# Graph network, two layers: the closing visits one step ahead of the projection, with one-hots of ten closing steps made as the stage begins

### What is the reference?

```python
edge_index = jnp.stack([src, dst])
x = _layernorm(x + _L0_gnn_ref(x, edge_index, edge_weight1, ...), axis=-1)
x = _layernorm(x + _L1_gnn_ref(x, edge_index, 6250, L1_gnn_W, L1_gnn_b), axis=-1)

def _L1_gnn_ref(entity_emb, entity_triangle_index, num_triangles, W, b):
    src_idx, dst_idx = entity_triangle_index
    msgs = entity_emb[src_idx]
    agg = jax.ops.segment_sum(msgs, dst_idx, num_segments=num_triangles)
    counts = jax.ops.segment_sum(jnp.ones((src_idx.shape[0],)), dst_idx, num_segments=num_triangles)
    agg = jnp.where(counts[:, None] > 0, agg / jnp.maximum(counts, 1.0)[:, None], agg)
    return jax.nn.relu(agg @ W.T + b)
```

### What was edited?

The one-hots of the first ten closing steps are made when the second layer begins, right after the block rows have been cleared, into seven places beside the ring region and three behind the ring. The one-hots of the last two closing steps are made in the two buffers of the main loop. TensorE multiplies the first closing step right behind the main loop, and from then on step j + 1 beside the projections of the blocks that step j - 1 made whole; VectorE adds step j + 1 beside the rows of the blocks projected before.

```diff
+        HOT_W = QT * NB
+        ring_end = ROWS_W + LATER_RING * CW
+        hot_places = [*range(BIG_W + RING0_W, BIG_W + RING0_W + 7 * HOT_W, HOT_W),
+                      *range(ring_end, ring_end + 3 * HOT_W, HOT_W)]
+        hot_ahead = [arena[:, w:w + HOT_W].rearrange("p (u n) -> p u n", u=QT) for w in hot_places]
+        MADE = len(hot_ahead)
...
             def aggregate(q, k_, beside=lambda u: None):
 
-                par = k_ % 2
+                closing = isinstance(q, int) and q >= TILE_QUADS
+                made = closing and q - TILE_QUADS < MADE
+                hot = hot_ahead[q - TILE_QUADS] if made else same1[:, (q - MADE if closing else k_) % 2, :, :]
...
-                pe.wait_ge(e[1]["hot"], q + 1)
-                if not isinstance(q, int) or q < TILE_QUADS:
+                if made:
+                    pe.wait_ge(s_ones, 3)
+                else:
+                    pe.wait_ge(e[1]["hot"], q - MADE + 1 if closing else q + 1)
+                if not closing:
                     pe.wait_ge(s_ring[k_], (q // WIDE + 1) * (16 * QT))
...
+            aggregate(TILE_QUADS, TILE_QUADS % WIDE)
             for j in range(TAIL):
                 pe.wait_ge(e[1]["acc"], QT * (TILE_QUADS + j))
...
-                if j < TAIL_QUADS:
-                    aggregate(TILE_QUADS + j, (TILE_QUADS + j) % WIDE, beside)
+                if j + 1 < TAIL_QUADS:
+                    aggregate(TILE_QUADS + j + 1, (TILE_QUADS + j + 1) % WIDE, beside)
...
+            def hots_ahead():
+                for j in range(MADE):
+                    for u in range(QT):
+                        v = (TILE_QUADS + j) * QT + u
+                        last = nc.vector.tensor_scalar(hot_ahead[j][:, u, :], nodes[:, :], vloc[:, v:v + 1],
+                                                       None, ALU.is_equal)
+                last.then_inc(s_ones, 1)
+
-            def one_hot_1(q, par):
-                if later(q, 2):
+            def one_hot_1(q, par, freed=None):
+                if freed is not None:
+                    dve.wait_ge(s["agg"], freed)
+                elif later(q, 2):
...
             def step_1(q, par):
-                if live(q + 1, QUADS):
+                if live(q + 1, TILE_QUADS):
                     one_hot_1(q + 1, 1 - par)
                 if isinstance(q, int) and q == 0:
                     clear_rows()
+                    hots_ahead()
...
+            accumulate(TILE_QUADS, 0)
             for j in range(TAIL + 1):
                 if j < TAIL:
                     counts(j)
                 before = list(whole_blocks(j - 1)) if j > 0 else []
-                if j < TAIL_QUADS:
-                    if j + 1 < TAIL_QUADS:
-                        one_hot_1(TILE_QUADS + j + 1, (j + 1) % 2)
-                    accumulate(TILE_QUADS + j, j % 2, lambda u: whole_row(before[u]) if u < len(before) else None)
+                if j < TAIL_QUADS - MADE:
+                    one_hot_1(TILE_QUADS + MADE + j, j % 2, QT * TILE_QUADS)
+                if j + 1 < TAIL_QUADS:
+                    accumulate(TILE_QUADS + j + 1, 0, lambda u: whole_row(before[u]) if u < len(before) else None)
                 else:
                     for q in before:
                         whole_row(q)
```

More of the change, by code:

```diff
@@ L207, in gnn @@
         wt = cut([H, D])
+        HOT_W = QT * NB
+        ring_end = ROWS_W + LATER_RING * CW
+        hot_places = [*range(BIG_W + RING0_W, BIG_W + RING0_W + 7 * HOT_W, HOT_W),
+                      *range(ring_end, ring_end + 3 * HOT_W, HOT_W)]
+        assert 7 * HOT_W <= (2 * TABLES + 4 + 2) * D and ring_end + 3 * HOT_W <= BIG_W + RING0_W
+        hot_ahead = [arena[:, w:w + HOT_W].rearrange("p (u n) -> p u n", u=QT) for w in hot_places]
+        MADE = len(hot_ahead)
         scr = sb("scr", [P, QT, P])
@@ L968, in aggregate @@
                         pe.wait_ge(e[1]["acc"], (q - 1) * QT + u + 1)
-                    nc.tensor.matmul(ps[0:NB, u, 0:CW], same1[:, par, u, :],
+                    nc.tensor.matmul(ps[0:NB, u, 0:CW], hot[:, u, :],
                                      ring[:, bass.ds(at[u], 1), :].rearrange("p a c -> p (a c)"),
                                      start=True, stop=True).then_inc(e[1]["agg"], 1)
-                    if not isinstance(q, int) or q < TILE_QUADS:
+                    if not closing:
                         nc.tensor.matmul(ps[:, PK, :], identh[:, :],
```

### Where does the old version spend its time?

The page is one execution under the profiler, slowest core; times in us unless marked ns, Lnnn a source line. Parts: engine busy times, 40 slices in busy tenths (PEclk is TensorE's granted clock), DMA queues, the critical chain, the costliest instruction groups (busy, mean ns, idle before and its releaser), DMA issues.

```text
span 4210.8 us, 77347 instructions
## 1 busy us (share of the span) xinstructions
PE 3191.9 (76%) x16199; PEld 2362.2 (56%) x16200; DVE 2685.7 (64%) x12039; ACT 1538.6 (37%) x2782; POOL 3009.9 (71%) x2641
## 2 busy tenths in 40 slices
PE   6777777777777777777777777879777777777776
PEld 4555666556566666556656655658544444444445
DVE  5576666666666666666666666767755555455557
ACT  1345545555555455555555555554300000000005
POOL 1568888888888888888888888761277777777763
PEclk9989899999999999999998999999888888888888
DMA  6845555555555555555555555575533333333324
GB/s 197 268 107 95 94 93 94 95 93 94 95 93 93 95 94 93 94 94 93 94 95 93 93 95 94 81 141 162 162 104 104 104 104 104 104 104 105 104 85 118
DMA packets 315269, 455.28 MB, mean 108 GB/s; under 512 B 51946, under 2 KB 255302, under 8 KB 314950
## 3 DMA queue, kind: packets, MB, share of 16 engines
q0 software_dynamic: 206400, 353.53, 43.4%
q1 hardware_dynamic: 103317, 93.80, 7.7%
q10 hardware_dynamic: 5232, 5.12, 0.5%
HBM read 296.41 MB, written 155.62 MB: 107 GB/s over the span
## 4 chain that ended last, share of the span: by engine, by line
POOL 37%; PE 21%; issue 20%; DMA 14%; DVE 6%; DVEq 1%; SPq 1%; ACT 1%; ACTq 0%; POOLq 0%
POOL sum L660 19%; POOL arena L649 16%; DMA arena<-x_tab,esrc 9%; PE ps L969 9%; DMA sum<-arena,sidx 4%; PE ps L973 3%; PE ps L923 2%; POOL arena L692 2%; PE ps L873 2%; PE ps L833 1%; DVE arena L1525 1%; PE ps L941 1%; DVE arena L1732 1%; PE ps L782 1%; PE ps L998 1%
## 5 line engine op out<-in xcount | busy, mean ns | idle before, releaser
L660 POOL DMA_INDIRECT sum<-arena,sidx x832 | 1313.1, 1578 | 291.8 <-issue 247.7
L649 POOL DMA_INDIRECT arena<-p_tab,esrc x832 | 817.3, 982 | 353.5 <-issue 245.8
L692 POOL DMA_INDIRECT arena<-x_tab,esrc x832 | 793.9, 954 | 284.1 <-issue 145.4
L969 PE MATMUL ps<-arena 128*125 x1760 | 665.7, 467 | 328.3 <-DMA arena<-x_tab,esrc 280.5
L873 PE MATMUL ps<-w,arena 128*128 128x256 f32 x3328 | 834.4, 383 | 3.9 <-ACT arena L1096 3.9
L1493 DVE TENSOR_TENSOR arena<-ps,arena 128x256 f32 x880 | 373.7, 425 | 599.4 <-DMA arena<-p_tab,esrc 471.0
L969 PEld LDWEIGHTS ps<-arena 128*125 128x125 f32 x1760 | 379.8, 226 | 591.9 <-issue 509.2
L1732 DVE TENSOR_TENSOR arena<-ps,arena 125x257 f32 x880 | 374.6, 426 | 507.3 <-PE ps L969 476.1
L873 PEld LDWEIGHTS ps<-w,arena 128*128 128x128 f32 x3328 | 567.9, 191 | 121.3 <-issue 4.9
L843 PE MATMUL ps<-ident,arena 128*128 128x128 f32 x1664 | 269.5, 314 | 478.1 <-DVE arena L1525 478.1
L833 PE MATMUL ps<-arena 128*128 128x256 f32 x1664 | 522.9, 471 | 2.0 <-ACT arena L1086 1.9
(11 more groups left out here) (190 smaller groups left out, 4052.1 us busy)
## 6 DMA issues: line engine op xcount, KB each, us to landing
arena<-loc_tab SPq DMA_DIRECT2D x220, 125.0 KB
sum<-scr POOLq DMA_DIRECT2D x20, 1280.0 KB, 9.0
arena<-sum SPq DMA_DIRECT2D x200, 128.0 KB, 2.2
arena<-p_tab,esrc POOLq DMA_INDIRECT x832, 2.8
sum<-arena,sidx POOLq DMA_INDIRECT x832
arena<-x_tab,esrc POOLq DMA_INDIRECT x832, 2.7
arena<-x_tab SPq DMA_DIRECT2D x50, 128.0 KB, 2.1
p_tab<-arena SPq DMA_DIRECT2D x25, 224.0 KB
```

Source lines behind the costliest of these rows:

```text
L649: pool.indirect_dma_start(out=ring0[:, tile % RING, :], out_offset=None, in_=p_tab[:, :], in_offset=bass.IndirectOffsetOnAxis(ap=esrc[:, t ...
L660: pool.indirect_dma_start(out=sums[u][:, :], in_=tot[:, par, u, :], in_offset=None, out_offset=bass.IndirectOffsetOnAxis(ap=sidx[:, par, u ...
L692: pool.indirect_dma_start(out=ring[:, tile % LATER_RING, 0:D], out_offset=None, in_=x1_tab[:, :], in_offset=bass.IndirectOffsetOnAxis(ap=e ...
L969: nc.tensor.matmul(ps[0:NB, u, 0:CW], same1[:, par, u, :], ring[:, bass.ds(at[u], 1), :].rearrange("p a c -> p (a c)"), start=True, stop=T ...
```

### What were the times without the change?

| | us |
|---|---|
| median of three runs (4213.93 to 4218.96) | 4215.64 |
| the profiled execution, its own time | 4212.56 |
| its span | 4210.8 |
| VectorE busy in the span | 2685.7 (64%) |
| TensorE matmul busy | 3191.9 (76%) |
| GpSimd busy | 3009.9 (71%) |
| gathers of the second layer, 832, line 692 | 793.9 |
| first gather of the second layer starts at | 3032.77 |
| first closing visit on TensorE starts at | 4089.68 |

### What did the forecast say?

VectorE was taken to set the closing stage's pace, TensorE close behind, and GpSimd's gathers the pace before it. 7.8 + 4 - 1.5 = 10.3 us less gave 4205.3 us, between 4200 and 4211.5 us.

### Did it help?

About level: a run takes 0.24% less time than it did.

The changed kernel takes 4207.44 us (median of 11 runs, 4203.06 to 4213.26) beside 4217.20 us for the kernel before (11 runs): 9.8 us less, ratio 0.9976 with a 95% interval of 0.9968 to 0.9984. Measured again beside later experiments it took 4211.11 us beside 4217.08 us, 6.0 us less, ratio 0.9982 (0.9973 to 0.9991).

A forecast was written before the change was run, and what follows sets the result against it.

The forecast's parts named there:

- The one-hots' removal: Closing stage: 36 of 44 one-hot tiles leave VectorE, 0.216 us each, so 7.8 us of 9.5 us go.
- The boundary at which TensorE waits for the last accumulation: Between closing steps: of 7.1 us in which accumulations waited for TensorE, about 4 go; the rest stays.
- 1.5 us of more waiting for x: Closing stage: rows closer together wait more for loads of x, two in flight; 2.2 us now, 1.5 us more.
- The start of the second layer: Forty one-hots made ahead cost 8.6 us there; GpSimd's gathers may be 40 us ahead of TensorE, so counted as nothing.
- The rival by which a lower TensorE clock would keep half of the gain: Closing stage: loads or a lower TensorE clock keep half the gain; likelier than 4219.2 us, no separate chance given.

### Why was the prediction right, and where its sum was not?

The main cause of the measured gain is the new order of the visits. (The closing part is what follows the start of the last gather; the closing steps alone begin at VectorE's start on the last product of the gathered steps.) In the kernel before, TensorE began a closing step only when VectorE had added all four products of the step before, and VectorE then waited for the first product, 7.1 us in all. With the visits one step ahead and nothing else changed, that wait fell to 0.7 us, and the kernel took 4210.9 us beside 4218.9 us (ratio 0.9983, 0.9974 to 0.9992). The closing steps alone shrank from 122.35 to 115.8 us, by 6.6 us; the whole change took them to 113.8 to 114.7 us in three traces. The one-hots made ahead, alone, gave nothing that can be told: 4217.4 beside 4218.9 us (ratio 0.9998, 0.9989 to 1.0006).

- The total was right: 10.3 us less was forecast and 9.8 us less measured, 4205.3 us forecast and 4207.4 us measured. Measured again the change won 6.0 us, to 4211.1 us. The traces show 7.7 to 8.5 us in the closing steps. The total was right partly by luck, because two errors cancelled.
- The one-hots' removal was counted with 36 tiles of 0.216 us, 7.8 us. This was right as work removed (VectorE's one-hots in the closing part went from 9.5 to 1.7 us) and wrong as time won: the closing steps of the whole change are only 1.1 to 2.0 us shorter than those of the new order alone, and in time the two can't be told apart (ratios to the kernel before 0.9976 and 0.9982, and 0.9983). The step that failed is that busy time on the engine that sets the pace was taken for time on the path. At each boundary the one-hots covered the load of four block numbers into registers. With them gone 0.55 us of idle time stood in their place, and at the one boundary where the two traces were compared only 0.27 of 0.85 us was won. With the block numbers in registers ahead of time, the same one-hots were worth 5.4 us, and with four buffers for x as well 6.4 us, near the 7.8 us of the sum.
- The boundary at which TensorE waits for the last accumulation was counted with 4 us. That was too small: the new order is worth 6.6 us in the closing steps, about what VectorE's wait for TensorE's products fell by, 7.1 to 0.7 us. The forecast kept 3 us of this wait, because TensorE's own work was thought to bound the first steps; it did not. The traces of the two kernels with and without the new order are 9.0 us apart from the last gather's start on, but 2.4 us of that are the last gathered step, which TensorE ran at a granted clock of 0.50 in the one and 1.00 in the other.
- Against the change stood 1.5 us of more waiting for x. It did not show: those waits were 2.2 us before and 1.1 us after. But the loads do hold the closing steps back. With four buffers instead of two they were 5.1 to 6.0 us shorter, and the time 4205.8 us beside 4211.1 us.
- The start of the second layer was counted with nothing, and that was nearly right. The one-hots made ahead took 8.27 us there, and making them three times over (24.8 us) left the kernel at 4208.9 us beside 4211.1 us. From first to last gather the time grew by 0.3 to 1.5 us through the one-hots made ahead, however often they were made. This small cost is measured, its cause is not.
- The rival by which a lower TensorE clock would keep half of the gain had a real mechanism and did not come true here. Keeping TensorE at work through its four waits in the kernel before brought its granted clock from 0.94 to 0.98 in the closing part, and neither the closing steps (122.35 and 122.85 us) nor the time (ratio 0.9994, 0.9985 to 1.0003) shows a gain; the added work itself cost about 2 us at one place, so as much may be hidden.

The register load is close to a figure of the Trainium skill, DMA: Bandwidth & Descriptors, section Latency and other measured facts, which gives about 600 ns as the floor of a `tensor_load`; the trace here shows 0.55 to 0.56 us of idle time, a little below it, where nothing covers the load, and does not show the load itself.

What is left open: why four buffers for x win more than the waits for x show, what the small cost in the gathers' stretch is, and how much of the gain varies with TensorE's clock by execution. Three traces with the whole change's closing code gave 113.8, 114.6 and 114.7 us for the closing steps alone, so those seem to vary little; the last gathered step ahead of them took 2.8 to 4.5 us in the same three.

### What carries over to other kernels?

Before counting an instruction's busy time as a gain, look at what runs beside it on the same engine's sequencer and on the engine it waits for: a register load, a semaphore, another engine's round trip. If one of these is about as long, removing the instruction alone gives little, and removing both gives more than the sum of each alone: here 1.1 to 2.0 us, 1.5 us, and 6.9 us for both. A dependency that makes one engine wait for the whole of another's step is often worth more than the work inside the step: here 6.6 us against 1.1 to 2.0. Before a difference between two traces is put down to a change, check that a stretch which the change doesn't touch took equally long in both: here one such step differed by 2.4 us. When a change is made of two parts, time them apart before keeping both.

### What did the runs show of the hardware that was not expected?

- A load of four register values from SBUF costs VectorE 0.55 to 0.56 us when no instruction is under way beside it, and there is no idle time where 0.87 us of one-hots run beside it. VectorE took 48 registers for the closing steps beside its others, and the boundary then closed: from the reciprocal to the accumulation 0.19 us instead of 0.73 us.

```profile
4123.62 0.18 DVE L1785 RECIPROCAL cnt<-cnt 125x4 f32<-125x4 f32 x1
4123.81 0.43 DVE L1761 TENSOR_TENSOR arena<-ps,arena 125x257 f32 x1
```

- The same program showed a granted TensorE clock of 1.00 throughout the closing steps in one execution and 0.83 to 0.94 in another, with 122.6 and 130.6 us for the closing part. The waits behind which the clock fell to 0.61 to 0.66, between its levels of 1.2 and 2.4 GHz, were 2.1 to 3.8 us long where they were in one piece; in the changed kernel a wait of 2.55 us left it at 1.00 (4116 to 4124 us). So the length of a wait doesn't tell alone. The Trainium skill, TensorE: Matmul & The Clock Gate, Part 1, section What's actually happening, says that the monitor's window runs freely, so that the moment of the clock's rise depends on where in it the first matmul lands; two executions of one program with different clocks fit that, and no run here shows the window itself.
- The last gathered step, the same work for TensorE in every version, ran at a granted clock of 1.00 in nine of fourteen traces, at 0.50 in three and at 0.62 and 0.65 in two, and took 2.8 to 5.2 us with it. One program gave 0.65 in one execution and 1.00 in another.
- A profile's waits for a DMA can be too low a bound for what a deeper buffer wins: 1.8 to 2.9 us of waits were put down to the loads of x in the closing parts of three traces, and four buffers won 5.1 to 6.0 us. The additions of x took longer in the changed kernel (439 ns on average against 418 ns before), but they took 442 ns also with the block numbers loaded ahead and four buffers, where no wait for x is left, so that isn't where the rest lies.
